# Dealing the FFN's second- and third-layer matmuls one for one among the value products of an attention kernel

**Profile.** One profiled execution on the slowest core, in us unless ns is written; L12 is line 12 of the kernel. 1 busy time (PEld: TensorE's weight loads), 2 busy tenths in 40 slices (PEclk: granted clock), 3 DMA queues, 4 the chain that ended last, 5 costly groups with the idle time before them and its releaser, 6 DMA issues.

```text
span 363.9 us, 6858 instructions
## 1 busy us (share of the span) xinstructions
PE 327.3 (90%) x2632; PEld 287.0 (79%) x2632; DVE 213.6 (59%) x568; ACT 134.2 (37%) x293; POOL 109.4 (30%) x117
## 2 busy tenths in 40 slices
PE   6177979999999999999999999999999999899874
PEld 5155859888988888988889788878888889788873
DVE  3456454654546677577745585858546665766431
ACT  2034231432423434343424262626234352433232
POOL 1655060150510607070703433243407040202011
PEclk9679665695875999899957998999858998999697
DMA  3870000000000000000000000000000000000001
GB/s 100 238 211 3 0 2 0 3 0 16 0 3 16 1 14 2 16 2 16 2 14 2 2 14 3 16 0 16 0 17 0 17 2 0 16 16 0 16 0 29
DMA packets 12542, 7.50 MB, mean 21 GB/s; under 512 B 1888, under 2 KB 11488, under 8 KB 12512
## 3 DMA queue, kind: packets, MB, share of 16 engines
q1 hardware_dynamic: 12512, 7.08, 7.0%
HBM read 4.98 MB, written 2.10 MB: 19 GB/s over the span
## 4 chain that ended last, share of the span: by engine, by line
PE 77%; issue 8%; DVE 6%; ACT 5%; POOL 2%; DMA 1%; POOLq 0%
PE misc_ps L304 20%; PE ffn_ps L373 15%; PE score_ps L288 10%; PE turned_ps L276 7%; PE misc_ps L384 5%; PE ffn_ps L360 5%; PE misc_ps L276 4%; PE misc_ps L343 3%; ACT probs L472 3%; PE misc_ps L318 3%; PE misc_ps L311 2%; PE misc_ps L333 2%; ACT v_bd L482 2%; PE misc_ps L334 2%; DVE row_max L616 2%
## 5 line engine op out<-in xcount | busy, mean ns | idle before, releaser
L562 POOL TENSOR_TENSOR rs<-ve,minus_half 128x2 f32<-128x2 f32 x32 | 23.4, 730 | 231.5 <-DVE ve L604 231.5
L304 PEld LDWEIGHTS misc_ps<-v_bd,probs 128*128 128x128 f32 x512 | 71.5, 223 | 18.0 <-ACT probs L472 14.8
L304 PE MATMUL misc_ps<-v_bd,probs 128*128 128x36 f32 x512 | 74.0, 307 | 12.1 <-ACT probs L472 10.8
L373 PE MATMUL ffn_ps<-h,w 128*128 128x256 f32 x512 | 74.4, 302 | 0.0
L373 PEld LDWEIGHTS ffn_ps<-h,w 128*128 128x128 f32 x512 | 69.2, 206 | 0.0
L464 ACT ACTIVATE h<-ffn_ps 128x512 fp32r<-128x512 f32 x64 | 38.1, 597 | 63.1 <-PE ffn_ps L373 52.5
L472 ACT ACTIVATE probs<-turned_ps 128x512 f32<-128x512 f32 x64 | 38.5, 602 | 57.2 <-PE misc_ps L304 49.2
L627 DVE SCALAR_TENSOR_TENSOR h<-ffn_ps,h 128x512 fp32r<-128x512 f32 x48 | 32.1, 687 | 34.2 <-ACT h L464 34.0
L616 DVE TENSOR_REDUCE row_max<-score_ps 128x8 f32<-128x512 f32 x64 | 43.7, 684 | 12.4 <-PE score_ps L288 12.3
L637 DVE RECIPROCAL inv_den<-misc_ps 64x16 f32<-64x16 f32 x64 | 16.3, 255 | 53.6 <-PE misc_ps L304 52.9
L276 PE MATMUL turned_ps<-ident,shifted 128*128 128x128 f32 x256 | 46.3, 311 | 1.2 <-DVE shifted L619 1.2
(11 more groups left out here) (69 smaller groups left out, 333.2 us busy)
## 6 DMA issues: line engine op xcount, KB each, us to landing
out_dram<-x_all SPq DMA_DIRECT2D x16, 128.0 KB, 1.8
x_all<-in_x_dram SPq DMA_DIRECT2D x1, 512.0 KB, 4.8
ctx_all<-in_ctx_dram SPq DMA_DIRECT2D x1, 512.0 KB, 6.2
x_all<-in_x_dram SPq DMA_DIRECT2D x1, 384.0 KB, 5.7
ctx_all<-in_ctx_dram SPq DMA_DIRECT2D x1, 384.0 KB, 6.4
k_sb<-in_L_ffn_k_dram SPq DMA_DIRECT2D x1, 256.0 KB, 4.9
x_all<-in_x_dram SPq DMA_DIRECT2D x1, 128.0 KB, 2.2
ctx_all<-in_ctx_dram SPq DMA_DIRECT2D x1, 128.0 KB, 2.3
```

The lines of the kernel that those rows point to most:

```text
L304: mm = pe.matmul(o[:, hp * OC:(hp + 1) * OC].rearrange("p (b c) -> p b c", b=2), probs[hp // 2][:, 2 * p + hp % 2, :], v_bd[c % 2][:, 2 * ...
L373: mm = pe.matmul(ffn_ps[f % 2][:, j * CH:(j + 1) * CH], w1[:, k, m * P:(m + 1) * P], h1[:, part, k, :], start=(k == 0 and part == 0), stop ...
```

**Old kernel.**

| | before |
|---|---|
| time, median of 3 | 392.17 us (368.49 to 393.99) |
| profiled execution | 365.93 us, span 363.9 us |
| mean granted TensorE clock | 0.845 |
| PE busy | 327.3 us (90%) |
| PEld, DVE busy | 287.0 us (79%), 213.6 us (59%) |
| value products (L304), PE | 74.0 us, 512 instructions |
| second layer (L373), PE | 74.4 us, 512 instructions |
| third layer (L384), PE | 21.5 us, 128 instructions |
| copy of the third layer's result (L542), ACT | 373 ns each |

**Computes.**

```python
x = x + xattn(layernorm(x), ctx, ctx)        # softmax(q k^T / sqrt(8)) v, then w_o
h = concat([ln(x), -ln(x)])                  # 4096 tokens
h = s0 * (h @ sign(k0));  h = relu(h) * 2    # 256 -> 512
h = s1 * (h @ sign(k1));  h = relu(h) * 2    # 512 -> 512
x = x + s2 * (h @ sign(k2))                  # 512 -> 128
```

**Modification.** The matmuls of layer1(c, 3) leave their place ahead of the scores and are issued in pairs, one pair behind each of the eight products of values(c, 0). The matmuls of layer2 leave their place ahead of the second value product and are issued behind its last four products. ScalarE's and VectorE's evictions move with them, the third layer takes the other shared bank (0 instead of 1, and behind pv1 in the order of uses), and ScalarE waits for the third layer of the chunk before ahead of writing the second half of h2. The diff:

```diff
@@ -54,7 +54,7 @@
 
 MISC = [
     ("out_t0", 3, 0), ("out_t1", 3, 1), ("front_t", 0, 0), ("wo", 3, 1), ("qk", 0, 0), ("v", 1, 0),
-    ("xn2_t", 3, 1), ("pv0", 2, 0), ("y_t", 4, 1), ("pv1", 2, 1), ("y", 4, 0),
+    ("xn2_t", 3, 1), ("pv0", 2, 0), ("pv1", 2, 1), ("y_t", 4, 0), ("y", 4, 0),
 ]
 
 LOADS = [(0, 1, None), (1, 4, None), (4, 8, 1), (8, 16, 2)]
@@ -294,16 +294,19 @@
                 wait(pe, exp_done, UNITS * c + u - 1)
                 turn(turned_ps[u % 2], 0, shifted[u % 2][:].rearrange("p (a k) -> p a k", k=P), UH // 2).then_inc(scores_turned, 1)
 
-            def values(c, p):
-
-                pe.wait_ge(exp_done, UNITS * (c + 1))
-                if p == 0:
-                    kept(pe, "v", c)
-                o = misc(f"pv{p}", c)
-                for hp in range(HP):
+            def values(c, p, first=0, end=HP):
+
+                if first == 0:
+                    pe.wait_ge(exp_done, UNITS * (c + 1))
+                    if p == 0:
+                        kept(pe, "v", c)
+                    misc(f"pv{p}", c)
+                o = misc_of(f"pv{p}")
+                for hp in range(first, end):
                     mm = pe.matmul(o[:, hp * OC:(hp + 1) * OC].rearrange("p (b c) -> p b c", b=2),
                                    probs[hp // 2][:, 2 * p + hp % 2, :], v_bd[c % 2][:, 2 * p:2 * p + 2, hp, :], start=True, stop=True)
-                mm.then_inc(pv_made, 1)
+                if end == HP:
+                    mm.then_inc(pv_made, 1)
 
             def turn_attn(c, p):
                 kept(pe, f"pv{p}", c)
@@ -361,29 +364,34 @@
                                        start=(part == 0), stop=(part == 1))
                 mm.then_inc(ffn_made, 1)
 
-            def layer1(c, f):
-
-                pe.wait_ge(ffn_lo, 3 * c + f - 1)
-                for j in range(2):
+            def layer1(c, f, first=0, end=2 * FM):
+
+                if first == 0:
+                    pe.wait_ge(ffn_lo, 3 * c + f - 1)
+                for jk in range(first, end):
+                    j, k = divmod(jk, FM)
                     m = 2 * (f - 2) + j
-                    for k in range(FM):
-                        if f == 2 and j == 0 and k == 2:
-                            pe.wait_ge(ffn_lo, 3 * c + 2)
-                        for part in range(2):
-                            mm = pe.matmul(ffn_ps[f % 2][:, j * CH:(j + 1) * CH], w1[:, k, m * P:(m + 1) * P], h1[:, part, k, :],
-                                           start=(k == 0 and part == 0), stop=(k == FM - 1 and part == 1))
-                mm.then_inc(ffn_made, 1)
-
-            def layer2(c):
-
-                pe.wait_ge(h2_lo, c + 1)
-                pe.wait_ge(ffn_lo, 3 * (c + 1))
-                o = misc("y_t", c)
-                for k in range(FM):
+                    if f == 2 and jk == 2:
+                        pe.wait_ge(ffn_lo, 3 * c + 2)
                     for part in range(2):
-                        mm = pe.matmul(o[:, 0:CH], w2[:, k, :], h2[:, part, k, :],
+                        mm = pe.matmul(ffn_ps[f % 2][:, j * CH:(j + 1) * CH], w1[:, k, m * P:(m + 1) * P], h1[:, part, k, :],
                                        start=(k == 0 and part == 0), stop=(k == FM - 1 and part == 1))
-                mm.then_inc(yt_made, 1)
+                if end == 2 * FM:
+                    mm.then_inc(ffn_made, 1)
+
+            def layer2(c, k):
+
+                if k == 0:
+                    pe.wait_ge(h2_lo, c + 1)
+                    misc("y_t", c)
+                if k == 2:
+                    pe.wait_ge(ffn_lo, 3 * (c + 1))
+                o = misc_of("y_t")
+                for part in range(2):
+                    mm = pe.matmul(o[:, 0:CH], w2[:, k, :], h2[:, part, k, :],
+                                   start=(k == 0 and part == 0), stop=(k == FM - 1 and part == 1))
+                if k == FM - 1:
+                    mm.then_inc(yt_made, 1)
 
             def keep_warm(times):
 
@@ -416,9 +424,6 @@
 
                 if live(i - 2):
                     turn_scores(i - 2, 2)
-                if live(i - 4):
-                    layer1(i - 4, 3)
-
                 if i == 1:
                     keep_warm(16)
                 if live(i - 1):
@@ -434,19 +439,25 @@
                 if live(i - 3):
                     pe.wait_ge(xn2_done, i - 2)
                     turn(misc("xn2_t", i - 3), 0, xn2).then_inc(xn2_turned, 1)
-                if live(i - 2):
-                    values(i - 2, 0)
+                for n in range(HP):
+                    if live(i - 2):
+                        values(i - 2, 0, n, n + 1)
+                    if live(i - 4):
+                        layer1(i - 4, 3, n, n + 1)
                 if closing(i):
                     layer0(i - 3, 0)
                     layer0(i - 3, 1)
-                if live(i - 4):
-                    layer2(i - 4)
                 if live(i - 1):
                     turn_scores(i - 1, 0)
                 if live(i - 2):
-                    values(i - 2, 1)
+                    values(i - 2, 1, 0, 4)
                 if live(i - 3) and not closing(i):
                     layer0(i - 3, 0)
+                for n in range(4):
+                    if live(i - 2):
+                        values(i - 2, 1, 4 + n, 5 + n)
+                    if live(i - 4):
+                        layer2(i - 4, n)
                 if live(i - 4):
                     kept(pe, "y_t", i - 4)
                     turn(misc("y", i - 4), 0, y_t[:].rearrange("p (t d) -> p t d", d=P)).then_inc(y_made, 1)
@@ -461,6 +472,8 @@
                 h = h1 if f < 2 else h2
                 act.wait_ge(ffn_made, FT * c + f + 1)
                 m = 2 * (f % 2)
+                if f == 3:
+                    wait(act, yt_made, c)
                 act.activation(h[:, 0, m:m + 2, :], ffn_ps[f % 2][:].rearrange("p (m t) -> p m t", m=2), ACT.Relu).then_inc(ffn_hi, 1)
                 if f == 2:
                     wait(act, h2_lo, c)
@@ -523,9 +536,6 @@
 
                 if live(i - 2):
                     exp(i - 2, 2)
-                if live(i - 4):
-                    hi_ffn(i - 4, 3)
-
                 if live(i - 1):
                     keep_v(i - 1)
                 if live(i - 2):
@@ -534,16 +544,19 @@
                     act.wait_ge(xn2_turned, i - 2)
                     act.copy(xn2_t[:, 0, :], misc_of("xn2_t")[:, 0:CH]).then_inc(xn2_hi, 1)
 
+                if live(i - 4):
+                    hi_ffn(i - 4, 3)
                 if closing(i):
                     hi_ffn(i - 3, 0)
                     hi_ffn(i - 3, 1)
-                if live(i - 4):
-                    act.wait_ge(yt_made, i - 3)
-                    act.copy(y_t[:], misc_of("y_t")[:, 0:CH]).then_inc(free_misc("y_t"), 1)
                 if live(i - 1):
                     exp(i - 1, 0)
                 if live(i - 3) and not closing(i):
                     hi_ffn(i - 3, 0)
+                if live(i - 4):
+                    act.wait_ge(yt_made, i - 3)
+                    act.copy(y_t[:], misc_of("y_t")[:, 0:CH]).then_inc(free_misc("y_t"), 1)
+                if live(i - 3) and not closing(i):
                     hi_ffn(i - 3, 1)
 
 
@@ -705,8 +718,6 @@
                 if live(i - 2):
                     shift(i - 2, 3)
 
-                if live(i - 4):
-                    lo_ffn(i - 4, 3)
                 if live(i - 1):
                     shift(i - 1, 0)
                 if i == 0:
@@ -719,6 +730,8 @@
 
                 if live(i - 1):
                     shift(i - 1, 1)
+                if live(i - 4):
+                    lo_ffn(i - 4, 3)
                 if live(i - 2):
                     normalise_attn(i - 2, 0)
                     normalise_attn(i - 2, 1)
```

**Outcome.** Slower: a run takes 11.2% more time than it did.

The changed kernel is slower: 411.17 us (median of 4, 406.77 to 424.64) against 380.33 us (median of 4, 364.35 to 393.99) for the kernel before. The ratio is 1.112, with a 95% interval of 1.084 to 1.141.

A forecast was written before the change was run, and what follows sets the result against it. TensorE was taken to bound the kernel, its granted clock deciding a turn's length. 364 − 25 (falls) − 3 (later falls) + 23 (new waits) = 359 us, a little more if some falls remain: 361 us, range 346 to 388.

The forecast's parts named there:

- TensorE bounds the kernel and its clock sets a turn's length: Steady turns: TensorE busy nearly throughout; a turn takes 17.94 us at the high clock, 23.66 us with a fall inside.
- The clock falls turn after turn at the first value product: Idle time before the value products and thin products run at 1.00, the next stretch at 0.52, turn after turn.
- The loss of about 25 us: Eleven turns starting from 73.77 to 278.29 us last 222.4 us; at 17.9 each they would take 197.
- Dealing saves no TensorE time, since both kinds of pass load a full weight: Sixteen value passes take 1.98 us, sixteen FFN passes 2.15 us; alternating them was expected to keep that pace.
- Filling the thin stretch keeps the clock up there: At the value products: dealt FFN passes fill the thin stretch with streaming, so most clock falls were expected to vanish.
- I expect most falls to vanish: Clock falls in the thin stretch mostly go: 25 us back, and 3 us for later falls.
- the term of −28 us: Clock part of the sum: 25 us for falls in the eleven turns and 3 us for later falls, both subtracted.
- the strongest to the other side: New gaps of idle TensorE make the clock fall as often as before: 385 us or more; slower by over 2%: 0.21.
- The new waits: TensorE waits 1.0 us for VectorE's last shift, 0.3 for normalising, 0.5 for the copy; 23 us over 13 full turns.
- the gain forecast: Whole kernel: from 364 us to a predicted 361 us, with faster by over 2% given 0.60.

**Why the prediction was wrong.**

Forecast were 361 us and a faster kernel; it became slower, 411.17 us. **The main cause: the new order makes TensorE wait three times a turn, 3.05 us together in a turn at the high clock (1.28 us for ScalarE's copy of the third layer's result, 1.16 us for VectorE's last shift, 0.61 us for the normalising of the first value product), and the longest of these gaps also makes the clock fall in nearly every turn, which cancels what the dealing wins.** Between the profiled executions, idle time ahead of the three instructions that wait rose from 6.3 to 46.0 us, while the span rose by 42.4 us. With ScalarE's copy put ahead of the exponential that delayed it, and first-layer matmuls put in front of the instruction that waits for it, the copy's gap was gone, the two others stayed, and the median was 379.42 us, 31.8 us less.

- *TensorE bounds the kernel and its clock sets a turn's length: right for the kernel before.* A turn took 17.94 us at the high clock and 23.66 us with a long fall before the change. After it the turns take 20.68 us and some 23.8 us, and the waits for ScalarE and VectorE set their length too: TensorE's busy share went from 90% to 81%.
- *The clock falls turn after turn at the first value product: the place was right, the count was not.* Six of the eleven turns had a fall, four long and two short. The loss of about 25 us was summed over all eleven and holds.
- *Dealing saves no TensorE time, since both kinds of pass load a full weight: right, within 0.1 us a turn.* The 32 dealt instructions take 3.78 us; the sixteen value passes and the sixteen FFN passes by themselves took 1.80 + 2.08 = 3.88 us.
- *Filling the thin stretch keeps the clock up there: right, and shown.* With the second layer's half put back ahead of the scores and nothing else, the falls came behind the value products again. The low-clock time from 72 to 340 us rose from 68.3 to 129.8 us, and no execution had a mean clock above 0.780, where with the half dealt none was below 0.812.
- *"I expect most falls to vanish", worth 25 + 3 us: the step that failed.* They moved behind the gap of the copy, and ten of the eleven turns now have one, each shorter than the long falls of before. Low-clock time from 72 to 340 us was 65.1 us before and 68.3 us after. Over eleven turns the falls cost about 25 us before and 32 us after (259.1 us less eleven times 20.68), so the term of −28 us came out at about +6. With the copy's gap and the one ahead of the scores filled by 19 useless transposes a turn, the clock stayed at 1.00 from 67.5 to 343.5 us and the kernel took 387.07 us, 24.1 us less than without them. The prediction named this way as the strongest to the other side (gaps of idle TensorE that let the clock fall), at 385 us or more, and gave a slower kernel a chance of 0.21. The counts are of one execution of each kernel, among the shortest of both. The longer executions of the kernel before had clocks down to 0.749, the changed kernel's none below 0.812, so in a typical execution the change may still save falls; that is not shown.
- *The new waits, forecast as 1.0 + 0.3 + 0.5 = 1.8 us a turn and 23 us in all: right in kind and place, too small.* They measured 1.16, 0.61 and 1.28 us, and 39.7 us in all; the high-clock turn grew by 20.68 − 17.94 = 2.74 us. The copy was sized as its own 0.37 us and a handover. But ScalarE's list puts the next chunk's first exponential ahead of it, which overwrites operands of the value products and so starts only when the last of them is done (226.24 us), and then a ReLU: the copy starts at 227.22 us.
- *Even with the clock held, the gain forecast is not seen.* With the copy's wait gone a turn takes 19.81 us, 1.87 us over before, and those are the shift's and the normalising's waits (1.26 + 0.61 us). Thirteen full turns of that are 24 us, about all that the clock could give back. The lowest time was 372.45 us against 362.88 us for the kernel before; the medians, 379.42 against 395.43 us, go the other way, since the clock of the kernel before was lower in most executions.

The Trainium skill, page "TensorE: Matmul & The Clock Gate", section "HAM oscillation — how this bites in real kernels", describes a loop that waits in each iteration, loses the clock there and starts the next one cold. The trace agrees in part: ten of the eleven turns that start from 72.11 to 307.42 us have their fall, all behind the copy's gap, but the clock is back before the next turn starts (low from 248.5 to 255.5 us in the turn that ends at 259.73 us). In the page's example the engine waits for a DMA, for longer than the 2 us or so that an iteration computes; here the fall comes with far shorter waits, 1.28 us for ScalarE and 0.61 us a little earlier.

Left open: what the new place of the third layer does by itself. With the second layer's half put back and the copy moved ahead of the exponential, only the dealt third layer and these two moves set the kernel apart from the one before. It took 352.49 to 386.84 us at mean clocks of 0.784 to 0.878, where the kernel before took 362.88 to 403.21 us at 0.749 to 0.853. So the third layer's dealing cost nothing that these executions show, and 352.49 us is the lowest time of all; whether it is a gain, four executions do not settle. Open too is the kernel with the half put back and the copy's gap left: its clock was the lowest of all (0.613 to 0.780), and no run shows why.

**What to carry to other kernels.**

When dense matmuls are moved to fill a thin stretch, look for what they covered where they stood: here the end of VectorE's shift (1.16 us a turn once uncovered) and ScalarE's copy (1.28 us). For each moved product, follow its eviction down the other engine's list and price what stands ahead of it, since the wait is the sum of that list and not the one instruction. A gap costs its own length at the high clock and may cost the clock as well; filling it with useless work for TensorE is a cheap way to tell the two apart.

**What the runs showed of the hardware.**

- Extra work made the kernel faster: 19 transposes a turn took the median from 411.17 to 387.07 us. The turn itself got no shorter than a high-clock turn without them (20.9 and 20.68 us); the low-clock time from 72 to 340 us went from 68.3 us to none.
- One gap more or less decided here: with the waits of 1.26 and 0.61 us left in each turn the clock held at 1.00 for 242 us (71.5 to 313.5), and with one of 1.28 us more it fell in nearly every turn.
- A stretch in which TensorE is counted busy throughout can still lose the clock: behind a gap of 0.70 us and value products that stream 36 columns per weight load, with the second layer's half put back, the granted clock was 0.90 in a stretch with 3.00 of 3 us busy and 0.50 in the next. With 256-column passes dealt among the same products, behind the same gap, it stayed at 1.00.
